# VectorE's order in a delta-rule attention kernel: output sums ahead of the transposition, the second head's P behind the right side

## The edit

VectorE alone is touched. `add_out(two, (2, 3))` moves from behind `lower_blocks` to between `diagonal_blocks` and `spread_blocks`. `p_blocks` now forms the P of one value head; the first head's stays where it was, the second head's comes behind `right_side(before)`. No instruction is added or removed.

```diff
-            def p_blocks(n):
+            def p_blocks(n, r):
 
-                if n.at_least(2):
+                if not r and n.at_least(2):
                     dve.wait_ge(s_o, n.lin(4, -4))
-                for r in range(REP):
-                    dec = decay[:, n.lin(1), r]
-                    for c in range(2):
-                        ...
+                dec = decay[:, n.lin(1), r]
+                for c in range(2):
+                    ...
@@
                 normalize(n)
                 diagonal_blocks(n)
+                if two is not None:
+                    add_out(two, (2, 3))
                 spread_blocks(n)
                 lower_blocks(n)
-                if two is not None:
-                    add_out(two, (2, 3))
-                p_blocks(n)
+                p_blocks(n, 0)
                 if before is not None:
                     right_side(before)
+                p_blocks(n, 1)
                 split_z(n)
```

More of the change, by code:

```diff
@@ L831, in lower_blocks @@
                         dec[rows, :, :, HALF:2 * HALF], ALU.mult).then_inc(s_a21, 1)
-            def p_blocks(n):
-                if n.at_least(2):
+            def p_blocks(n, r):
+                if not r and n.at_least(2):
                     dve.wait_ge(s_o, n.lin(4, -4))
-                for r in range(REP):
-                    dec = decay[:, n.lin(1), r]
-                    for c in range(2):
[L840 to L843, removed]
+                dec = decay[:, n.lin(1), r]
+                for c in range(2):
+                    nc.vector.scalar_tensor_tensor(p1[:, n.slot, r, :, c * SEQ:(c + 1) * SEQ], kq1v[:, :, 0], parity[c],
+                                                   dec[:, :, 0:2 * HALF], ALU.mult, ALU.mult).then_inc(s_p, 1)
+                    nc.vector.scalar_tensor_tensor(p2[:, n.slot, r, :, c * HALF:(c + 1) * HALF], kq2v[:, :, 0], parity[c],
+                                                   dec[:, :, 2 * HALF:], ALU.mult, ALU.mult).then_inc(s_p, 1)
             def right_side(n):
```

## What the kernel has to compute

```python
qkvz = einsum('bsh,ph->bsp', x, W_qkvz)          # then a 4-tap causal convolution and SiLU on q, k, v
q, k = l2norm(q), l2norm(k)
def step(state, ts):                             # for each of the tokens of a sequence
    q_t, k_t, v_t, g_t, b_t = ts
    state = state * g_t[..., None, None]
    kv_mem = einsum('bhk,bhkv->bhv', k_t, state)
    delta = b_t[..., None] * (v_t - kv_mem)
    state = state + einsum('bhk,bhv->bhkv', k_t, delta)
    return state, einsum('bhk,bhkv->bhv', q_t, state)
core = core * rsqrt(mean(core * core) + EPS) * (1.0 + norm_w) * silu(z)
out  = einsum('bsv,hv->bsh', core, W_out)
...
x = x + cross_attention(layernorm(x), ctx)
x = x + ffn(layernorm(x))
```

## Baseline

| | |
|---|---|
| median time | 826.43 us |
| time of the profiled execution | 826.15 us, span 824.4 us |
| TensorE matmul busy | 725.2 us (88%) |
| VectorE busy | 654.0 us (79%) |
| ScalarE busy | 507.0 us (62%) |
| GpSimd busy | 527.5 us (64%) |
| granted TensorE clock, mean of the span | 0.959 |
| reload of the identity (`sub_x<-in_eye`), issue to landing | 3.0 us |
| load of the inverse (`xinv<-scr_x`), issue to landing | 2.2 us |

### Its profile

The page is one execution under the profiler, slowest core; times in us unless marked ns, Lnnn a source line. Parts: engine busy times, 40 slices in busy tenths (PEclk is TensorE's granted clock), DMA queues, the critical chain, the costliest instruction groups (busy, mean ns, idle before and its releaser), DMA issues. The chain is left out here.

```text
span 824.4 us, 16998 instructions
## 1 busy us (share of the span) xinstructions
PE 725.2 (88%) x5330; PEld 586.2 (71%) x5330; DVE 654.0 (79%) x1236; ACT 507.0 (62%) x907; POOL 527.5 (64%) x1030
## 2 busy tenths in 40 slices
PE   5975899898989898989898989898989998772788
PEld 4544478777777777877787777777787877661368
DVE  4959859888888888888888888888888887348783
ACT  3676758484848485848585748575757575122661
POOL 3506768677777777777777786778686853693200
PEclk9999899999999999999999999999999999995979
DMA  3100020211112111202020202020302036100001
GB/s 104 56 0 27 18 74 23 70 28 65 41 49 56 34 42 47 65 25 68 22 56 33 57 33 79 11 65 25 85 5 65 2 86 235 33 0 0 2 0 52
DMA packets 54258, 37.80 MB, mean 46 GB/s; under 512 B 39120, under 2 KB 43472, under 8 KB 53840
## 3 DMA queue, kind: packets, MB, share of 16 engines
q1 hardware_dynamic: 54224, 37.38, 15.7%
HBM read 32.12 MB, written 5.24 MB: 45 GB/s over the span
## 5 line engine op out<-in xcount | busy, mean ns | idle before, releaser
L782 DVE SCALAR_TENSOR_TENSOR arena<-bank,w_tap,arena 128x504 f32<-128x504 f32 (+2 forms) x384 | 255.0, 727 | 28.1 <-ACT arena L497 25.3
L378 POOL TENSOR_TENSOR sub_t<-sub_a,sub_x 128x126 f32<-128x126 f32 (+22 forms) x476 | 176.1, 370 | 119.2 <-DVE sub_a L818 71.5
L380 POOL TENSOR_TENSOR sub_x<-sub_x,sub_t 128x126 f32<-128x126 f32 (+22 forms) x476 | 185.0, 389 | 37.3
L1030 PE MATMUL bank<-x_hi,w_split 128*128 128x512 f32 x512 | 189.9, 419 | 6.1 <-POOL w_split L366 3.8
L1030 PEld LDWEIGHTS bank<-x_hi,w_split 128*128 128x128 f32 x512 | 98.1, 192 | 41.1 <-DVE arena L782 14.3
L1179 PE MATMUL bank<-w_out,core 128*128 128x256 f32 x512 | 122.4, 388 | 3.1 <-DVE core L868 2.2
L497 ACT ACTIVATE arena<-bank,w_tap 128x512 f32<-128x512 f32 x128 | 85.9, 686 | 43.3 <-PE bank L1030 43.3
L1179 PEld LDWEIGHTS bank<-w_out,core 128*128 128x128 f32 x512 | 97.2, 193 | 19.2 <-DVE core L868 2.4
L1030 PE MATMUL bank<-x_lo,w_split 128*128 128x512 f32 x256 | 101.4, 396 | 0.0
L1030 PE MATMUL bank<-x_hi,wz_split 128*128 128x512 f32 x256 | 93.5, 417 | 7.5 <-DVE arena L782 6.8
L396 POOL TENSOR_TENSOR sqsum<-sqsum,osq 128x1024 f32<-128x1024 f32 x32 | 77.3, 2417 | 20.7 <-DVE sub_x L756 17.7
(11 more groups left out here) (153 smaller groups left out, 1424.1 us busy)
## 6 DMA issues: line engine op xcount, KB each, us to landing
w_raw<-in_w_qkv SPq DMA_DIRECT2D x16, 512.0 KB, 4.5
w_out<-in_w_out SPq DMA_DIRECT2D x16, 257.0 KB, 3.9
wz_raw<-in_w_z SPq DMA_DIRECT2D x16, 256.0 KB, 3.2
sub_x<-in_eye SPq DMA_DIRECT2D x16, 256.0 KB, 3.0
scr_x<-sub_x SPq DMA_DIRECT2D x16, 256.0 KB, 2.0
xinv<-scr_x SPq DMA_DIRECT2D x128, 32.0 KB, 2.2
arena<-in_w SPq DMA_DIRECT2D x2, 1024.0 KB, 5.0
attn<-in_x SPq DMA_DIRECT2D x2, 512.0 KB, 3.9
```

The costliest lines, as they stand in the source:

```text
L378: nc.gpsimd.tensor_tensor(sub_t[:, 0:c, 0:r], a_col, x_row, ALU.mult).then_inc(s_sub, 1)
L380: nc.gpsimd.tensor_tensor(sub_x[:, 0:c, s + 1:], sub_x[:, 0:c, s + 1:], sub_t[:, 0:c, 0:r], ALU.subtract).then_inc(s_sub, 1)
L782: ins = nc.vector.scalar_tensor_tensor(out, pre, w_tap[n.slot][:, blk * TAPS + tap:blk * TAPS + tap + 1], out, ALU.mult, ALU.add)
L1030: ins = mm(out, split[:, a, col(kc)], x[:, kc, x_cols], start=(k == 0), stop=(k == len(terms) - 1))
```

## Measured

Change in run time: -3.8%.

The changed kernel takes 796.82 us (median of 4 runs, 795.55 to 797.85) beside 827.01 us for the kernel before: a ratio of 0.9623, 95% interval 0.9606 to 0.964, about 30 us less.

What follows compares the result with a forecast made beforehand. TensorE was taken to bound the repeated steps of about 40.5 us. About 1.5 us in each of 14 steps, 21 us, plus 3 us from slow solves; 826.4 less 22 gave about 804 us, range 797 to 818.

Steps and rivals of the forecast that it cites:

- The sums end TensorE's wait: Ahead of the solve's first matmuls: VectorE's late output sums end TensorE's idle time; moved earlier, the 2.3 to 2.5 us go.
- With half of P behind it, the right side comes sooner: VectorE's right side, at 440.66 after 1.07 us of waiting, would be ready by 438.4.
- VectorE's own queue gives back only its 1.6 us of idle time up to the gating: VectorE up to the first gating: only its idle time returns, about 1.5 us in each of 14 steps, 21 us.
- the other limit: GpSimd's substitution start to the identity's reload landing: a 38.6 us loop that can't be shortened here, allowing 1.8 us per step.
- Half of the four slow solves vanish: Solve matmuls slower after the wait, 3.43 for 2.02 us: half of four such cases vanish, 3 us more.
- The sum: Total over 14 steps: 21 us, 3 us more from slow solves; 826.4 less 22 gives about 804 us.
- The transposition starts 1.3 us later: GpSimd's substitution starts 1.29 us later, covered by 5.05 us of waiting; if paid 14 times, 844 us; chance of slower 0.06.

## Looking back

### Why the prediction was right in direction and too small in size

The main cause, outright: before the change VectorE added two output sums behind the transposition and the lower blocks, and these sums free the two banks that TensorE's next solve (16 matmuls) writes. TensorE stood idle for 2.3 to 2.5 us in each of 14 steps, and behind four of these waits its granted clock was at the lower level. With the sums moved ahead of the transposition, and nothing else changed, the kernel took 797.38 us. With the whole change the 14 steps take 542.40 us where they took 572.65, and the kernel 796.82 us where it took 827.01.

- *The sums end TensorE's wait.* Right. With the sums alone moved, the ratio to the kernel before was 0.963 (0.9608 to 0.9652), the whole gain; with the sums left in place and only P split, the kernel took 828.23 us (ratio 1.0006). In both kernels with the sums behind the lower blocks the solve started 0.79 or 0.80 us after they began, in each of 28 steps; with the sums between the transposition and the lower blocks it was 0.74 to 0.76 us in each of 14.
- *With half of P behind it, the right side comes sooner.* It doesn't. The right side started 4.42 us behind the solve before the change, 4.44 us with only P split and 4.47 us in the changed kernel: it follows TensorE, for which VectorE waits 1.07, 2.57 and 1.22 us at this place. Only with the sums moved and all of P left ahead of it did the right side come about 0.5 us later, and the kernel took no longer for it (797.38 us).
- *VectorE's own queue gives back only its 1.6 us of idle time up to the gating, so about 1.5 us a step come back, 21 us.* This is the step that failed, by its reason and by its size. VectorE's queue was not the limit: with only P split it waited 1.5 us longer for TensorE ahead of the right side than before, and in the changed kernel it is still idle for about 5 us in a step of 38.57. The splitting of P made TensorE wait 0.29 to 0.57 us for the gating in each step, but the sums moved without it gave the same time, and P split without them lengthened nothing. In size, 14 steps went from 566.7 us without the extra time of the slow solves (40.48 each) to 542.40 us (38.74 each): 1.74 us a step, 24.3 us. That is close to the other limit that the prediction had worked out and not used, the loop of substitution, store, loads and reload of the identity: 38.6 us, which allows 1.9 us less than 40.5 (the prediction has 1.8). In the changed kernel substitutions start 38.66 us apart, and in 13 of 14 steps each waits for the reload. Yet the loop is not shown to be the only limit. With the reload issued ahead of the loads of the inverse, the substitutions no longer waited for it, but the mean step was 38.62 us, against 38.81: the loads then start 0.4 us later behind the store, and TensorE still waited for them in 8 of 14 steps.
- *Half of the four slow solves vanish, 3 us.* This term was halved without a reason. The four solves at a lowered clock took 1.48, 1.42, 1.41 and 1.63 us more than the usual 2.02 us, 5.9 us together, and none is left. In the middle periods of the six profiles, one execution of each kernel, slow solves stand only behind waits of 2.25 to 2.52 us (eight of 28 such waits, in the kernel before and with only P split). None stands in the 56 steps of the other four kernels, where TensorE waits at most 1.37 us ahead of a solve.
- *The sum.* The terms, 21 and 3, add up to 24 us, but 22 were subtracted, and the prediction gives no reason for the 2 us between. Measured were 24.3 and 5.9, together 30.2 us between the first and the last solve. By which side of the lower bound of 797 us the time came out was chance: it missed by 0.2 us, and the four runs went from 795.55 to 797.85. The 8 us between the forecast gain and the measured one were not chance.
- *The transposition starts 1.3 us later.* Harmless, as argued. GpSimd had 5 us of waiting; with the transposition not delayed (sums behind it) it waits for the reload all the same, 2.80 us, and the kernel took 799.71 us (ratio 0.9665), not less.

What stays open is why the steps alternate once the reload is out of the way, and how far a shorter chain from the transposition to the solve would take the step towards the 37.8 us that TensorE is busy in it.

### What to carry to other kernels

A wait that the profile puts down to "issue" can be a wait for several semaphores whose last one is a short instruction of another engine, far down that engine's queue: list what the waiting instruction needs, find which of it ended within a microsecond before the start, see whether the distance is the same in every step (here 0.79 or 0.80 us in 28 of 28), and check with a variant that moves it by a known amount. Work that frees a bank or a buffer for the bounding engine belongs ahead of work that feeds an engine with microseconds of slack. When a wait goes, count all that hung on it, the slow instructions behind it too, and take the nearest of the remaining limits (here a loop of 38.6 us) as the new step rather than the idle time that one engine's queue shows in a single period. A wait that appears in the trace is not yet a cost: the one for the gating came with the split of P in every step and left the time as it was.

### What the runs showed of the hardware

- Lulls of 2.25 to 2.52 us were followed by a lower granted clock in some cases, not in all: behind 8 of 28 of them the next 16 matmuls took 3.43 to 3.65 us for 2.02. In the middle periods of the other four kernels, with waits of at most 1.37 us ahead of the solve, it never was so. The last solve, behind the middle periods, stands behind 4.08 to 4.29 us of waiting in all six profiles and took 2.98 to 3.78 us in each.
- The store of the inverse to DRAM (256 KB) takes 2.0 us from issue to landing, each load back (32 KB) 2.2 us, and the reload of the identity (256 KB) 3.0 us. The Trainium skill, "DMA: Bandwidth & Descriptors", section "Anatomy of one DMA — SWDGE (gpsimd) path", puts about 2.0 us of fixed cost on a DMA that GpSimd issues, most of it for the completion. The DMAs here are issued by SyncE, so no run shows that figure itself; their whole times, with the moving of the data in them, begin at the same 2.0 us.
